# Gelu outputs in 160 places, the first feed-forward product of the next group beside all four row tiles of the second, a subtraction queued later

## The chip, the cores and the metric

One Trainium2 chip, all 8 NeuronCores. Each core runs the same program on its own half of the query rows of one of four sequences; the cores do not talk to each other. A core has the engines PE (TensorE, matmul), DVE (VectorE), ACT (ScalarE), POOL (GpSimd) and SP (SyncE, which here only issues DMA transfers). Each engine works through its own list of instructions in order and waits on semaphores that the others raise. The metric is device microseconds of the slowest core.

## What is computed

A transformer layer in "sandwich" form: x = x + LN(attention(LN(x))), then x = x + LN(ffn(LN(x))). The change touches the feed-forward part alone:

```python
h = einsum('bsd,df->bsf', x, w1) + b1          # d = 1024, f = 4096
h = float2fix(h, 8)                            # round to multiples of 1/256
h = pwlin_gelu_basic(h, 8, 8)                  # exact GELU at 33 points, linear between, rounded
out = einsum('bsf,fd->bsd', h, w2) + b2
return float2fix(out, 8)                       # then layer norm, then + x
```

## The kernel before

A core owns 2048 rows (16 row tiles of 128). It runs in stages: layer norm and transposes of x, attention per head pair, the output projection with two layer norms (its result, normalized and transposed, is `xl2T`), and then the feed-forward stage, which is the one that matters here.

The rows go through the feed-forward stage in four groups g of 512 rows (four row tiles tl). For a group there are two products:

- The first product. For each of 32 tiles ft of 128 hidden features, `f_mm` (L728) makes 8 matmuls of 512 columns into one of two PSUM banks `pF`, with a weight tile `w1s` that SP loads four tiles ahead. Then a chain of small steps turns the bank into rounded gelu values: `f_u` (ACT, L744) adds the bias and rounds, which frees the bank; `f_split` (DVE, L751) cuts the number into a table point and a remainder, `f_g` (ACT, two Gelu activations, L759), `f_d`, `f_m` and `f_y` (DVE) interpolate, and `f_hq` (ACT, L785) casts the result to bf16 into `hq`. `chain_step(n, g)` (L860) queues, in one go, the pieces of the chain that are due when tile n is through PE: the Gelus of tile n-1, the differences of n-2 and n-3, the cast of n-4 and the bias step of n. One call is a tick.
- The second product. For each row tile, `o_mm` (L797) makes 64 matmuls over all 32 hidden tiles, and two more for the bias, into one of two PSUM tiles `pO`: 66 matmuls. Four pieces follow it, put in the list `late` by `group2` and taken from it one a tick: `o_a` (DVE) rounds the result out of PSUM, `o_b` (DVE and POOL) makes the statistics of the layer norm and also queues on ACT the subtraction of the mean from the residual (L834, `ot` from `x2in`, 128x1024 elements) and on SP the load of the residual for two row tiles on, the third is empty, and `o_c` (DVE) multiplies, adds and stores.

`both` takes turns between two generators: four matmuls of the first product, four of the second. What may run beside what is set by the space in `hq`. It holds the gelu outputs of one group, 32 tiles of 512 columns, that is 128 places of 128 columns, one place for each (hidden tile, row tile). When row tile tl of the second product is done, one place of each hidden tile is free, 32 places, enough for 8 hidden tiles of the next group. `hq_free` holds, for a quarter of the hidden tiles, the row tile whose end frees its places. So the order on PE before, for each group, is: row tile 0 alone; row tiles 1, 2 and 3, each beside 8 hidden tiles of the next group; then the last 8 hidden tiles of the next group alone. `fin` queues the last four ticks of a group's chain. The first 32 hidden tiles of the program run alone ahead of that, and the four row tiles of the last group alone behind it.

The file is

Of the kernel before, what the change touches and what calls it, by code (L numbers as in the profile page):

```python
# [19 lines left out]
NP = 16  # L20
MYN = NP * 128
NG = 4
# [7 lines left out]
def build_nc():  # L30
# [28 lines left out]
    def put(eng, fn, after=(), inc=False):  # L59


        need = {}
        for tok in after:
            if tok is not None and tok[1] > max(seen[eng].get(tok[0], 0), need.get(tok[0], 0)):
                need[tok[0]] = tok[1]
        seen[eng].update(need)
        todo = list(need.items())
        for s, v in todo[:-1]:
            ops[eng].append(lambda io, s=s, v=v: io.wait_ge(semh[s], v))
        last = todo[-1] if todo else None  # L70
        tok = None
        if inc:
            cnt[own[eng]] += 1
            tok = (own[eng], cnt[own[eng]])

        def run(io, last=last, fn=fn, tok=tok):
            i = fn(io)
            if last:
                i.wait_op(semh[last[0]], last[1], "sem-ge")
            if tok:  # L80
                i.then_inc(semh[tok[0]], 1)
        ops[eng].append(run)
        return tok
# [16 lines left out]
    def sb(nm, cols, ty, at=None):  # L100

        size = cols * (2 if ty == BF16 else 4)
        if at is None:
            at = addr["at"]
            addr["at"] = (at + size + 31) // 32 * 32
        return nc.alloc_sbuf_tensor_at(nm, [128, cols], ty, offset=at)
# [53 lines left out]
    xl2 = [sb(f"xl2_{i}", D, BF16, R3 + (52 + 2 * i) * K) for i in range(2)]  # L160
    xm = [sb(f"xm{i}", D, F32, R3 + (56 + 4 * i) * K) for i in range(2)]

    hq = sb("hq", 32 * 512, BF16, R3 + 32 * K)
    x2in = [sb(f"x2in{i}", D, F32, R0 + 4 * i * K) for i in range(2)]
    osb = [sb(f"osb{i}", D, F32, R0 + (8 + 4 * i) * K) for i in range(2)]
    ot = [sb(f"ot{i}", D, F32, R0 + (16 + 4 * i) * K) for i in range(2)]
# [9 lines left out]
    with stk:  # L176
# [61 lines left out]
        def stats2(k, t, neg=False, eps=1e-5):  # L238
            t = put("vector", lambda io: io.bn_aggr(  # L239
                out=mv[k][:], in_=bst[k][:].rearrange("p (a b) -> p a b", b=6)), after=[t], inc=True)  # L240
            t = put("gpsimd", lambda io: io.tensor_scalar(  # L241
                out=rs[k][:, 1:2], in0=mv[k][:, 1:2], scalar1=eps, scalar2=None, op0=ALU.add),
                after=[t], inc=True)
            t = put("gpsimd", lambda io: io.tensor_tensor(
                out=rs[k][:, 0:1], in0=rs[k][:, 1:2], in1=nhalf[:], op=ALU.pow),
                after=[t, t_vset], inc=True)
            if neg:
                t2 = put("gpsimd", lambda io: io.tensor_scalar(
                    out=rs[k][:, 2:3], in0=mv[k][:, 0:1], scalar1=-1.0, scalar2=None, op0=ALU.mult),
                    inc=True)  # L250
                t = put("gpsimd", lambda io: io.tensor_tensor(  # L251
                    out=nm[k][:], in0=rs[k][:, 2:3], in1=rs[k][:, 0:1], op=ALU.mult),
                    after=[t2], inc=True)
            return t
# [322 lines left out]


        ctx3 = ctx[:].rearrange("p (t c) -> p t c", t=NP)
        xl2T3 = xl2T[:].rearrange("p (c n) -> p c n", c=8)  # L580
        pUfree = [t_ctx, t_ctx]
        un = {"i": 0}
        pWfree = [t_ctx] * 3
# [88 lines left out]
        def c_xte(j):  # L672
            u, tm = C[j, "xt"]
            te = put("scalar", lambda io: io.copy(
                out=xl2T3[:, :, j * 128:(j + 1) * 128],
                in_=pU[u][:].rearrange("p (c n) -> p c n", c=8)), after=[tm], inc=True)
            pUfree[u] = te
            t_x2T[j] = te
# [21 lines left out]
        t_c1v, t_c1s, t_c1t = ("v", cnt["v"]), ("s", cnt["s"]), ("t", cnt["t"])  # L700


        hqv = hq[:].rearrange("p (a b t c) -> p a b t c", a=8, b=4, t=4)

        def slot_of(g, ft):


            if g % 2 == 0:
                return hqv[:, ft % 8, ft // 8]
            return hqv[:, ft % 8, :, ft // 8]  # L710

        w1free = [t_c1t] * 4
        pFfree = [t_c1v, t_c1v]
        t_hq = {}
        hq_free = {(-1, 0): [t_c1s, t_c1t, t_x2s[NP - 2], t_x2s[NP - 1]]}
        w1n = {"i": 0}
        t_w1l = {}
        order = [(g, ft) for g in range(NG) for ft in range(32)]
# [9 lines left out]
        def f_mm(n):  # L728
            g, ft = order[n]
            b = n % 2  # L730
            t = None
            for c in range(8):
                t = put("tensor", lambda io, c=c: io.matmul(  # L733
                    pF[b][:], w1s[n % 4][:, c * 128:(c + 1) * 128], xl2T3[:, c, g * 512:(g + 1) * 512],
                    start=(c == 0), stop=(c == 7)),
                    after=[t_w1l[n], pFfree[b], t_x2T[4 * g + 3]] if c == 0 else (), inc=(c == 7))
                if c % 4 == 3 and c < 7:
                    yield
            w1free[n % 4] = t
            if n + 4 < len(order):  # L740
                w1_load(n + 4)
            F[n, "mm"] = t

        def f_u(n):  # L744
            ft, b, k = order[n][1], n % 2, n % 2
# [38 lines left out]

        def f_hq(n):  # L785
            g, ft = order[n]
            a = [F[n, "y"]] + hq_free.get((g - 1, ft // 8), [])
            src = cy[n % 2][:].rearrange("p (t c) -> p t c", t=4)
            t_hq[n] = put("scalar", lambda io: io.copy(out=slot_of(g, ft), in_=src), after=a, inc=True)  # L789

        t_x2l, x2infree, osbfree, otfree, pOfree = {}, [t_c1s] * 2, [t_c1s] * 2, [t_c1s] * 2, [t_c1v] * 2

# [4 lines left out]
        def o_mm(g, tl):  # L797
            j = 4 * g + tl
            b = j % 2
            t = None  # L800
            for ft in range(32):
                for hf in range(2):
                    put("tensor", lambda io, ft=ft, hf=hf: io.matmul(  # L803
                        pO[b][:, hf * 512:(hf + 1) * 512], slot_of(g, ft)[:, tl, :],
                        w2s[:, ft * 1024 + hf * 512:ft * 1024 + (hf + 1) * 512],
                        start=(ft == 0), stop=False),
                        after=[t_hq[32 * g + ft], pOfree[b], t_w2] if hf == 0 else ())
                if ft % 2 == 1:
                    yield
            for hf in range(2):  # L810
                t = put("tensor", lambda io, hf=hf: io.matmul(
                    pO[b][:, hf * 512:(hf + 1) * 512], ones[:], b2row[:, hf * 512:(hf + 1) * 512],
                    start=False, stop=True), inc=True)
            hq_free[g, tl] = [t]
            F[j, "o"] = t
            yield

        def o_a(j):
            b = j % 2
            t = None  # L820
            for hf in range(2):
                sl = slice(hf * 512, (hf + 1) * 512)
                t = put("vector", lambda io, sl=sl: io.tensor_scalar(
                    out=osb[b][:, sl], in0=pO[b][:, sl], scalar1=RMAGIC, scalar2=RMAGIC,
                    op0=ALU.add, op1=ALU.subtract), after=[F[j, "o"], osbfree[b]], inc=True)
            pOfree[b] = t
            F[j, "oa"] = t

        def o_b(j):
            b = j % 2  # L830
            k, tk = stats((osb[b][:, 0:512], osb[b][:, 512:1024]), [F[j, "oa"]])
            F[j, "ok"] = k
            F[j, "or"] = stats2(k, tk, neg=True, eps=1e-5 * 65536.0)
            F[j, "ox"] = put("scalar", lambda io: io.activation(  # L834
                out=ot[b][:], in_=x2in[b][:], func=AF.Identity, bias=nm[k][:], scale=1.0),
                after=[F[j, "or"], t_x2l[j], otfree[b]], inc=True)
            x2infree[b] = F[j, "ox"]
            if j + 2 < NP:
                x2_load(j + 2)
# [19 lines left out]

        def chain_step(n, g):  # L860

            has = lambda i: 0 <= i < len(order) and order[i][0] == g
            if has(n - 1):
                f_g(n - 1)
            if has(n - 2):
                f_d(n - 2)
            if has(n - 3):
                f_y(n - 3)
            if has(n - 2):
                f_m(n - 2)  # L870
            if has(n - 4):
                f_hq(n - 4)
            if has(n):
                f_u(n)
                f_split(n)
# [12 lines left out]
        def run(gen):  # L888
            for _ in gen:
                pass  # L890
# [14 lines left out]
        def group2(g, tl):  # L905
            yield from o_mm(g, tl)
            j = 4 * g + tl
            late.extend([lambda: o_a(j), lambda: o_b(j), lambda: None, lambda: o_c(j)])

        run(group1(0, range(32)))  # L910
        for g in range(NG):
            fin(32 * g + 31)
            run(group2(g, 0))
            for tl in range(1, 4):
                if g + 1 < NG:
                    both(group1(g + 1, range(8 * (tl - 1), 8 * tl)), group2(g, tl))
                else:
                    while late:
                        tick()
                    run(group2(g, tl))  # L920
            if g + 1 < NG:
                run(group1(g + 1, range(24, 32)))
        while late:
            tick()
        for s, v in otfree:
# [95 lines left out]
```

How the kernel before makes its waits and increments, by code:

```python
def build_nc():  # L30
# [28 lines left out]
    def put(eng, fn, after=(), inc=False):  # L59
        need = {}
        for tok in after:
            if tok is not None and tok[1] > max(seen[eng].get(tok[0], 0), need.get(tok[0], 0)):
                need[tok[0]] = tok[1]
        seen[eng].update(need)
        todo = list(need.items())
        for s, v in todo[:-1]:
            ops[eng].append(lambda io, s=s, v=v: io.wait_ge(semh[s], v))
        last = todo[-1] if todo else None
        tok = None
        if inc:
            cnt[own[eng]] += 1
            tok = (own[eng], cnt[own[eng]])
        def run(io, last=last, fn=fn, tok=tok):
            i = fn(io)
            if last:
                i.wait_op(semh[last[0]], last[1], "sem-ge")
            if tok:
                i.then_inc(semh[tok[0]], 1)
        ops[eng].append(run)
        return tok
# [1 line left out]
    def dma(eng, out, in_, sem, after=()):  # L85
        need = {}
        for tok in after:
            if tok is not None and tok[1] > max(seen[eng].get(tok[0], 0), need.get(tok[0], 0)):
                need[tok[0]] = tok[1]
        seen[eng].update(need)
        for s, v in need.items():
            ops[eng].append(lambda io, s=s, v=v: io.wait_ge(semh[s], v))
        cnt[sem] = cnt.get(sem, 0) + 16
        ops[eng].append(lambda io: io.dma_start(out=out, in_=in_).then_inc(semh[sem], 16))
        return (sem, cnt[sem])
# [827 lines left out]
            tick()  # L924
        for s, v in otfree:
            ops["sync"].append(lambda io, s=s, v=v: io.wait_ge(semh[s], v))
```

## Time and profile before

| | |
|---|---|
| median of 3 runs | 1371.27 us |
| lowest, highest | 1370.85, 1464.08 us |
| profiled execution, its time | 1370.57 us |
| its span on the slowest core (core 4) | 1369.0 us |
| spans of all 8 cores | 1363.9 to 1369.0 us |
| PE, DVE, ACT, POOL busy in the span | 86%, 56%, 74%, 11% |
| feed-forward stage, first matmul to the end | 830.5 to 1369.0 us |

A profile shows, for one execution, when each instruction ran on each engine and what ended an engine's idle time. A row of the timeline gives the start, the duration, the engine, the source line, the operation with the tile that it writes and those that it reads, how many instructions are merged (x8) and, in brackets, the idle time ahead of it and the instruction that ended it. Matmuls overlap in the array, so four matmuls that are shown as 1.03 us long start again after 0.86 us: the pace is read from starts. Some matmul records are missing from a trace, so x63 may stand for 64. The granted clock of PE stands in the tables by stretch, as a share of 2.4 GHz.

### The profile page before, as it was taken

The numbers are of one execution on the slowest core, as the hardware profiler recorded it, in microseconds if no ns is written. First come the engines' busy times: TensorE is split into PE (matmuls) and PEld (weight loads), VectorE is DVE, ScalarE is ACT, GpSimd is POOL, SyncE is SP. The second block draws the span as 40 slices with busy tenths as digits, with TensorE's granted clock in tenths as the row PEclk, the third lists the DMA queues.
The fourth block names the chain that finished last, engine by engine and source line by source line (L and its number), as shares of the span: only waits on it lengthen the run. The fifth ranks groups of instructions, "written<-read, shape, count | busy, mean of one in ns | idle before, by whom it ended". The sixth has DMA issues, their size and how long they took to land.

```text
span 1369.0 us, 27247 instructions; the slowest of 8 cores (1363.9 to 1369.0 us)
## 1 busy us (share of the span) xinstructions
PE 1180.0 (86%) x11209; PEld 644.8 (47%) x11328; DVE 770.1 (56%) x1697; ACT 1011.2 (74%) x1290; POOL 144.2 (11%) x341
## 2 busy tenths in 40 slices
PE   1788999999999999999878986679997997999797
PEld 1555565566555556655544542224443443444243
DVE  5993433333343333333322985995886787678842
ACT  1668989999998999989996886884665656566621
POOL 3540010100101000000100540000000010000000
PEclk9999999999999999999889998999999999999999
DMA  9773143423525331111691764332332333233301
GB/s 243 237 177 65 24 75 55 76 51 55 80 50 83 54 65 25 33 26 28 106 154 43 223 212 146 93 85 85 100 108 78 100 100 103 83 96 119 108 32 62
DMA packets 62728, 127.90 MB, mean 93 GB/s; under 512 B 9478, under 2 KB 26118, under 8 KB 61964
## 3 DMA queue, kind: packets, MB, share of 16 engines
q1 hardware_dynamic: 53756, 100.98, 25.3%
q0 software_dynamic: 8848, 25.17, 12.7%
q8 instruction: 89, 1.46, 0.5%
q14 instruction: 35, 0.29, 0.1%
HBM read 117.73 MB, written 25.17 MB: 104 GB/s over the span
## 4 chain that ended last, share of the span: by engine, by line
PE 49%; ACT 25%; DVE 17%; issue 3%; POOL 2%; SPq 2%; DMA 2%; DVEq 0%; ACTq 0%; POOLq 0%
PE pjb L314 11%; ACT P L423 10%; PE pO L803 9%; PE acc L447 7%; PE S L408 7%; PE pjb L346 6%; ACT cu L746 4%; PE pF L733 3%; ACT g L764 3%; PE pW L616 3%; ACT g L761 3%; DVE cs L753 3%; ACT hq L789 3%; DVE kst L324 2%; SPq L95 2%
## 5 line engine op out<-in xcount | busy, mean ns | idle before, releaser
L423 ACT ACTIVATE P<-S,biasT 128x1024 bf16<-128x1024 f32 (+3 forms) x640 | 580.3, 993 | 55.4 <-PE S L408 51.4
L733 PE MATMUL pF<-xl2T,w1s 128*128 128x512 bf16 x1005 | 258.1, 389 | 67.6 <-ACT cu L746 63.0
L803 PE MATMUL pO<-w2s,hq 128*128 128x512 bf16 x1004 | 243.6, 379 | 1.1
L447 PEld LDWEIGHTS acc<-V,P 128*128 128x128 bf16 x4352 | 167.8, 99 | 69.0 <-DVE ctx L466 21.7
L408 PE MATMUL S<-Q,K 64*128 64x512 bf16 (+3 forms) x1280 | 184.7, 358 | 16.0 <-ACT P L423 13.0
L447 PE MATMUL acc<-V,P 128*128 128x66 bf16 x4352 | 189.7, 195 | 7.2 <-DVE ctx L466 7.2
L733 PEld LDWEIGHTS pF<-xl2T,w1s 128*128 128x128 bf16 x1024 | 97.8, 100 | 205.9 <-ACT cu L746 88.8
L314 PE MATMUL pjb<-xlT,W 128*128 128x512 bf16 x609 | 162.0, 382 | 33.3 <-DVE V L363 15.6
L429 DVE TENSOR_TENSOR P<-P,mask 128x256 bf16<-128x256 bf16 x256 | 74.5, 292 | 153.7 <-ACT P L423 149.2
L803 PEld LDWEIGHTS pO<-w2s,hq 128*128 128x128 bf16 x1024 | 100.2, 98 | 120.8
L761 ACT ACTIVATE g<-cs 128x512 f32<-128x512 int32 x128 | 80.5, 629 | 67.6 <-DVE cs L753 67.5
L324 DVE CAST kst<-pjb 128x512 bf16<-128x512 f32 x84 | 57.9, 689 | 116.0 <-PE pjb L314 116.0
L753 DVE TENSOR_SCALAR cs<-cu 128x512 int32<-128x512 int32 x128 | 54.5, 426 | 114.7 <-ACT cu L746 114.7
L346 PE MATMUL pjb<-W,xlT 128*128 128x128 bf16 x1792 | 118.2, 220 | 0.7
L346 PEld LDWEIGHTS pjb<-W,xlT 128*128 128x128 bf16 x1792 | 100.3, 98 | 38.2 <-issue 17.2
L746 ACT ACTIVATE cu<-pF,b1s 128x512 int32<-128x512 f32 x128 | 86.8, 678 | 34.4 <-PE pF L733 34.4
L314 PEld LDWEIGHTS pjb<-xlT,W 128*128 128x128 bf16 x672 | 51.5, 97 | 123.0 <-issue 38.0
L241 POOL TENSOR_SCALAR rs<-mv 128x1 f32<-128x1 f32 x80 | 34.4, 430 | 657.7 <-DVE mv L239 657.4
L834 ACT ACTIVATE ot<-x2in,nm 128x1024 f32<-128x1024 f32 x16 | 18.4, 1147 | 107.5 <-POOL nm L251 107.5
L764 ACT ACTIVATE g<-cs,q 128x512 f32<-128x512 int32 x128 | 90.3, 706 | 0.0
L781 DVE SCALAR_TENSOR_TENSOR cy<-g,g 128x512 int32<-128x512 f32 x128 | 87.7, 685 | 0.4
L775 DVE SCALAR_TENSOR_TENSOR g<-cr,g 128x512 f32<-128x512 int32 x128 | 87.6, 685 | 0.1
(78 smaller groups left out, 1070.3 us busy)
## 6 DMA issues: line engine op xcount, KB each, us to landing
w1s<-w1bf SPq DMA_DIRECT2D x128, 256.0 KB, 2.7
xst<-x_full SPq DMA_DIRECT2D x32, 512.0 KB, 9.3
K<-kst SPq DMA_DIRECT2D x128, 64.0 KB, 2.0
Q<-kst SPq DMA_DIRECT2D x128, 64.0 KB, 2.0
w1bf<-w POOLq DMA_DIRECT2D x32, 256.0 KB, 4.1
w2s<-w POOLq DMA_DIRECT2D x8, 1024.0 KB, 30.4
xin<-x_full SPq DMA_DIRECT2D x16, 512.0 KB, 5.1
x2scr<-x SPq DMA_DIRECT2D x16, 512.0 KB, 3.6
```

Source lines behind the costliest of these rows:

```text
L314: t = put("tensor", lambda io, c=c: io.matmul(pj[b][:], Wb[pb][w][:, c * 128:(c + 1) * 128], xlT3[:, c, col:col + 512], start=(c == 0), st ...
L346: t = put("tensor", lambda io, c=c, i=i, col=col: io.matmul(pj[b][:, i * 128:(i + 1) * 128], xlT3[:, c, col:col + 128], Wb[pb][2][:, c * 1 ...
L408: t = put("tensor", lambda io, o=o, r0=r0: io.matmul(S[s][:, o * 512 + c0:(o + 1) * 512], K2[pb][hh][r0:r0 + 64, j * 128:(j + 1) * 128], Q ...
L423: t = put("scalar", lambda io: io.activation(out=P3[:, :, c0:512], in_=S[s][:].rearrange("p (o c) -> p o c", o=2)[:, :, c0:512], func=AF.E ...
L447: io.matmul(acc[:, q * 66:(q + 1) * 66], P[p][:, o * 512 + q * 128:o * 512 + (q + 1) * 128], zv[:, o, j, hh, :], start=st, stop=sp, skip_g ...
L733: t = put("tensor", lambda io, c=c: io.matmul(pF[b][:], w1s[n % 4][:, c * 128:(c + 1) * 128], xl2T3[:, c, g * 512:(g + 1) * 512], start=(c ...
L746: F[n, "u"] = put("scalar", lambda io: io.activation(out=cu[k][:], in_=pF[b][:], func=AF.Identity, bias=b1s[:, ft:ft + 1], scale=256.0), a ...
L753: F[n, "s"] = put("vector", lambda io: io.tensor_scalar(out=cs[k][:], in0=cu[u][:], scalar1=-64, scalar2=None, op0=ALU.bitwise_and), after ...
L761: put("scalar", lambda io: io.activation(out=g0[kg][:], in_=cs[k][:], func=AF.Gelu, bias=0.0, scale=1.0 / 256), after=[F[n, "s"], F.get((n ...
L764: F[n, "g"] = put("scalar", lambda io: io.activation(out=g1[kg][:], in_=cs[k][:], func=AF.Gelu, bias=q25[:], scale=1.0 / 256), inc=True)
L781: F[n, "y"] = put("vector", lambda io: io.scalar_tensor_tensor(out=cy[n % 2][:], in0=g0[k][:], scalar=256.0, in1=g1[k][:], op0=ALU.mult, o ...
L803: put("tensor", lambda io, ft=ft, hf=hf: io.matmul(pO[b][:, hf * 512:(hf + 1) * 512], slot_of(g, ft)[:, tl, :], w2s[:, ft * 1024 + hf * 51 ...
```

## The change

- `hq` grows from 128 to 160 places (40 x 512 columns). The 8 KB more per partition lie ahead of the old ones, over the last quarter of `xl2T`; `xl2T` is now laid out by groups with group 0 last, so that what lies under the new places is read only by the first product of group 0. A function `place(g, ft)` gives each hidden tile of each group its four places (first place, distance between them), in a scheme that comes round in four groups. The four places of a tile stand next to each other, or 4 or 32 places apart; before they stood next to each other or 4 apart.
- `left` takes the part of `hq_free`: quarter 0 of group 1 waits for the last matmul of the first product of group 0, the other quarter 0s for row tile 3 two groups back, and quarter q for row tile q-1 of the group before.
- With a fifth more places, the first product of group g+1 is run beside all four row tiles of the second product of g, 8 hidden tiles to each. Row tile 0 no longer runs alone, nor do hidden tiles 24 to 31. The chain of ticks runs on over the groups' borders, and `fin` is called once, ahead of the last group.
- The subtraction on ACT and the load of the residual that follows it are taken out of `o_b` into `o_x`, which is queued two ticks later, with `o_c` one tick behind it (`late` has five pieces, was four).

```diff
-    hq = sb("hq", 32 * 512, BF16, R3 + 32 * K)
+    hq = sb("hq", 40 * 512, BF16, R3 + 24 * K)
...
-                out=xl2T3[:, :, j * 128:(j + 1) * 128],
+                out=xl2T4[:, NG - 1 - j // 4, :, (j % 4) * 128:(j % 4 + 1) * 128],
...
-            if g % 2 == 0:
-                return hqv[:, ft % 8, ft // 8]
-            return hqv[:, ft % 8, :, ft // 8]
+        places = hq[:].rearrange("p (s c) -> p s c", c=128)
+
+        def place(g, ft):
+
+            q, i = ft // 8, ft % 8
+            c, h = i // 2, i % 2
+            if g == 0:
+                return 32 * (q + 1) + 4 * i, 1
+            if g == 1:
+                return (4 * i, 1) if q == 0 else (32 + 4 * i + q - 1, 32)
+            if g == 2:
+                if q == 0:
+                    return 32 + 4 * i + 3, 32
+                return (32 * q + 16 * h + c if c < 3 else 16 * h + q - 1), 4
+            if q == 0:
+                return (128 + 16 * h + c if c < 3 else 16 * h + 3), 4
+            return (4 * (4 * h + q - 1) + c, 32) if c < 3 else (32 * q + 16 * h + 3, 4)
+
+        def slots_of(g, ft):
+            a, d = place(g, ft)
+            return places[:, a:a + 3 * d + 1:d, :]
...
             F[n, "mm"] = t
+            if n == 31:
+                left[1, 0] = [t]
...
-            a = [F[n, "y"]] + hq_free.get((g - 1, ft // 8), [])
+            a = [F[n, "y"]] + left.get((g, ft // 8), [])
...
-            hq_free[g, tl] = [t]
+            if tl < 3:
+                left[g + 1, tl + 1] = [t]
+            else:
+                left[g + 2, 0] = [t]
...
             F[j, "or"] = stats2(k, tk, neg=True, eps=1e-5 * 65536.0)
+
+        def o_x(j):
+            b, k = j % 2, F[j, "ok"]
             F[j, "ox"] = put("scalar", lambda io: io.activation(
...
-            late.extend([lambda: o_a(j), lambda: o_b(j), lambda: None, lambda: o_c(j)])
+            late.extend([lambda: o_a(j), lambda: o_b(j), lambda: None, lambda: o_x(j), lambda: o_c(j)])
...
         for g in range(NG):
-            fin(32 * g + 31)
-            run(group2(g, 0))
-            for tl in range(1, 4):
+            if g + 1 == NG:
+                fin(32 * g + 31)
+            for tl in range(4):
                 if g + 1 < NG:
-                    both(group1(g + 1, range(8 * (tl - 1), 8 * tl)), group2(g, tl))
+                    both(group1(g + 1, range(8 * tl, 8 * tl + 8)), group2(g, tl))
...
-            if g + 1 < NG:
-                run(group1(g + 1, range(24, 32)))
```

PE, at the end of the first product of group 0, where the second product begins. The kernel before (a row is the line, the operation, the tile written and those read; x64 are 64 matmuls in a row):

```order
L733 MATMUL pF0<-xl2T_123,w1s2_143 128x512 x8
L733 MATMUL pF1<-xl2T_123,w1s3_144 128x512 x8
L803 MATMUL pO0<-w2s_121,hq_134 128x512 x64
L811 MATMUL pO0<-b2row_51,ones_52 128x512 x2
L733 MATMUL pF0<-xl2T_123,w1s0_141 128x512 x4
L803 MATMUL pO1<-w2s_121,hq_134 128x512 x4
```

The same place after the change:

```order
L755 MATMUL pF0<-xl2T_123,w1s2_143 128x512 x8
L755 MATMUL pF1<-xl2T_123,w1s3_144 128x512 x8
L755 MATMUL pF0<-xl2T_123,w1s0_141 128x512 x4
L827 MATMUL pO0<-w2s_121,hq_134 128x512 x4
L755 MATMUL pF0<-xl2T_123,w1s0_141 128x512 x4
L827 MATMUL pO0<-w2s_121,hq_134 128x512 x4
```

The block of 64 matmuls of row tile 0 is gone; its matmuls stand in fours between those of the next group's first product, as the other row tiles' did before. At the far end of a group the eight rows "L733 ... x8" that stood ahead of each such block are gone in the same way.

ACT, beside a row tile of group 0, from the bias step `cu` of the tick in which `o_b` is queued. Before:

```order
L746 ACTIVATE cu1_146<-pF1,b1s_49 128x512
L834 ACTIVATE ot1_140<-x2in1_136,nm1_68 128x1024
L761 ACTIVATE g0_1_155<-cs2_149 128x512
L764 ACTIVATE g1_1_159<-cs2_149,q25_54 128x512
L789 CAST hq_134<-cy0_162 128x4x128
L746 ACTIVATE cu0_145<-pF0,b1s_49 128x512
```

After, from the same tick:

```order
L770 ACTIVATE cu1_146<-pF1,b1s_49 128x512
L785 ACTIVATE g0_1_155<-cs1_148 128x512
L788 ACTIVATE g1_1_159<-cs1_148,q25_54 128x512
L813 CAST hq_134<-cy0_162 128x4x128
L770 ACTIVATE cu0_145<-pF0,b1s_49 128x512
L785 ACTIVATE g0_2_156<-cs2_149 128x512
L788 ACTIVATE g1_2_160<-cs2_149,q25_54 128x512
L813 CAST hq_134<-cy1_163 128x4x128
L770 ACTIVATE cu1_146<-pF1,b1s_49 128x512
L864 ACTIVATE ot1_140<-x2in1_136,nm1_68 128x1024
```

The subtraction `ot` stood right behind the bias step of the tick that queues the statistics it needs; now two bias steps, four Gelus and two casts stand between.

## Rows read from the trace of the kernel before

**Rows 1.** Page, costliest groups: busy us, mean ns | idle before, what ended it.
```profile
L733 PE MATMUL pF<-xl2T,w1s 128*128 128x512 bf16 x1005 | 258.1, 389 | 67.6 <-ACT cu L746 63.0
L834 ACT ACTIVATE ot<-x2in,nm 128x1024 f32<-128x1024 f32 x16 | 18.4, 1147 | 107.5 <-POOL nm L251 107.5
```
**Rows 2.** Table by stretch: start:end length, busy PE, PEld, DVE, ACT, POOL, PEclk, DMA.
```profile
960.80:990.00 29.20, 27.99 (x129) 12.57 (x130) 23.71 (x46) 19.43 (x34) 1.84 (x4) 1.00 0.33 107
1019.40:1045.60 26.20, 16.28 (x64) 6.31 (x64) 21.14 (x41) 16.99 (x30) 1.84 (x4) 0.87 0.39 120
```
**Rows 3.** Timeline of PE, end of first product, row tile 0 alone, first mixed.
```profile
915.90 1.90 PE L733 MATMUL pF<-xl2T,w1s 128*128 128x512 bf16 x7 [0.93 <-ACT cu L746]
917.63 13.98 PE L803 MATMUL pO<-w2s,hq 128*128 128x512 bf16 x63
...
931.88 1.03 PE L733 MATMUL pF<-xl2T,w1s 128*128 128x512 bf16 x4
```
**Rows 4.** Timeline of PE, one mixed row tile, its wait, start of the next.
```profile
960.61 1.03 PE L733 MATMUL pF<-xl2T,w1s 128*128 128x512 bf16 x4
...
973.55 1.03 PE L803 MATMUL pO<-w2s,hq 128*128 128x512 bf16 x4
975.69 1.04 PE L733 MATMUL pF<-xl2T,w1s 128*128 128x512 bf16 x4 [1.11 <-ACT cu L746]
...
989.95 1.03 PE L733 MATMUL pF<-xl2T,w1s 128*128 128x512 bf16 x4
```
**Rows 5.** Timeline of PE, last 8 hidden tiles alone; start of the last group.
```profile
1019.37 5.46 PE L733 MATMUL pF<-xl2T,w1s 128*128 128x512 bf16 x24
...
1034.53 2.74 PE L733 MATMUL pF<-xl2T,w1s 128*128 128x512 bf16 x6 [6.87 <-ACT cu L746]
...
1045.60 13.98 PE L803 MATMUL pO<-w2s,hq 128*128 128x512 bf16 x63
...
1301.73 13.98 PE L803 MATMUL pO<-w2s,hq 128*128 128x512 bf16 x63
```
**Rows 6.** Timeline of all engines, around the wait of Rows 4.
```profile
966.85 0.69 ACT L746 ACTIVATE cu<-pF,b1s 128x512 int32<-128x512 f32 x1 [0.52 <-PE pF L733]
...
969.78 0.21 DVE L239 BATCH_NORM_AGGREGATE mv<-bst 128x2 f32<-128x12 f32 x1
...
971.98 0.19 POOL L251 TENSOR_TENSOR nm<-rs 128x1 f32<-128x1 f32 x1
972.26 1.15 ACT L834 ACTIVATE ot<-x2in,nm 128x1024 f32<-128x1024 f32 x1 [4.73 <-POOL nm L251]
...
974.96 0.68 ACT L746 ACTIVATE cu<-pF,b1s 128x512 int32<-128x512 f32 x1
```
**Rows 7.** Groups of DVE instructions, mixed stretch 932 to 1018 us: busy, mean ns.
```profile
L823 DVE TENSOR_SCALAR osb<-pO 128x512 f32<-128x512 f32 x6 | 3.8, 683 | 0.0
L843 DVE SCALAR_TENSOR_TENSOR ot<-osb,rs,ot 128x1024 f32<-128x1024 f32 x3 | 3.8, 1279 | 0.0
L234 DVE BATCH_NORM_STATS2 bst<-osb 128x6 f32<-128x512 f32 x3 | 2.1, 687 | 0.0
L235 DVE BATCH_NORM_STATS2 bst<-osb 128x6 f32<-128x512 f32 x3 | 2.0, 677 | 0.0
```
**Rows 8.** Groups of ACT copies by shape, whole span: busy, mean ns.
```profile
L789 ACT CAST hq<-cy 128x512 bf16<-128x512 int32 x128 | 76.8, 603 | 7.4 <-DVE cy L781 7.4
L282 ACT COPY xlT<-pT 128x1024 bf16<-128x1024 bf16 x32 | 31.9, 1017 | 46.7 <-PE pT L277 46.7
L606 ACT COPY ctxT<-pU 128x1024 bf16<-128x1024 bf16 x16 | 16.1, 1011 | 8.2 <-PE pU L595 8.2
```
**Rows 9.** Table by stretch for all cores; lines of core 0 (columns as Rows 2).
```profile
1217.00:1245.00 28.00, 26.83 (x125) 12.04 (x124) 22.93 (x45) 18.58 (x31) 1.84 (x4) 1.00 0.35 113
1246.00:1275.00 29.00, 27.80 (x125) 12.24 (x124) 23.67 (x47) 19.40 (x33) 1.84 (x4) 0.97 0.34 109
```
**Rows 10.** Timeline of ACT, the last cast of the program.
```profile
1310.83 0.62 ACT L789 CAST hq<-cy 128x512 bf16<-128x512 int32 x1 [0.78 <-DVE cy L781]
```

More of the change, by code:

```diff
@@ L579, in build_nc @@
         ctx3 = ctx[:].rearrange("p (t c) -> p t c", t=NP)
-        xl2T3 = xl2T[:].rearrange("p (c n) -> p c n", c=8)
+        xl2T4 = xl2T[:].rearrange("p (g c n) -> p g c n", g=NG, c=8)
         pUfree = [t_ctx, t_ctx]
@@ L700, in build_nc, with slot_of @@
         t_c1v, t_c1s, t_c1t = ("v", cnt["v"]), ("s", cnt["s"]), ("t", cnt["t"])
-        hqv = hq[:].rearrange("p (a b t c) -> p a b t c", a=8, b=4, t=4)
-        def slot_of(g, ft):
-            if g % 2 == 0:
-                return hqv[:, ft % 8, ft // 8]
-            return hqv[:, ft % 8, :, ft // 8]
+        places = hq[:].rearrange("p (s c) -> p s c", c=128)
[16 more added lines that the diff above has]
+            return places[:, a:a + 3 * d + 1:d, :]
+        def slot_of(g, ft, tl):
+            a, d = place(g, ft)
+            return places[:, a + tl * d, :]
         w1free = [t_c1t] * 4
@@ L714, in build_nc @@
         t_hq = {}
-        hq_free = {(-1, 0): [t_c1s, t_c1t, t_x2s[NP - 2], t_x2s[NP - 1]]}
+        left = {(0, 0): [t_c1s, t_c1t, t_x2s[NP - 2], t_x2s[NP - 1]]}
         w1n = {"i": 0}
@@ L733, in f_mm @@
                 t = put("tensor", lambda io, c=c: io.matmul(
-                    pF[b][:], w1s[n % 4][:, c * 128:(c + 1) * 128], xl2T3[:, c, g * 512:(g + 1) * 512],
+                    pF[b][:], w1s[n % 4][:, c * 128:(c + 1) * 128], xl2T4[:, NG - 1 - g, c, :],
                     start=(c == 0), stop=(c == 7)),
@@ L786, in f_hq @@
             g, ft = order[n]
-            a = [F[n, "y"]] + hq_free.get((g - 1, ft // 8), [])
+            a = [F[n, "y"]] + left.get((g, ft // 8), [])
             src = cy[n % 2][:].rearrange("p (t c) -> p t c", t=4)
-            t_hq[n] = put("scalar", lambda io: io.copy(out=slot_of(g, ft), in_=src), after=a, inc=True)
+            t_hq[n] = put("scalar", lambda io: io.copy(out=slots_of(g, ft), in_=src), after=a, inc=True)
         t_x2l, x2infree, osbfree, otfree, pOfree = {}, [t_c1s] * 2, [t_c1s] * 2, [t_c1s] * 2, [t_c1v] * 2
@@ L803, in o_mm @@
                     put("tensor", lambda io, ft=ft, hf=hf: io.matmul(
-                        pO[b][:, hf * 512:(hf + 1) * 512], slot_of(g, ft)[:, tl, :],
+                        pO[b][:, hf * 512:(hf + 1) * 512], slot_of(g, ft, tl),
                         w2s[:, ft * 1024 + hf * 512:ft * 1024 + (hf + 1) * 512],
@@ L860, in chain_step @@
         def chain_step(n, g):
-            has = lambda i: 0 <= i < len(order) and order[i][0] == g
+            has = lambda i: 0 <= i < len(order)
             if has(n - 1):
```

## The prediction

> **What bounds the kernel now.** I read the page first: its costliest groups say that the first product's matmuls lost 67.6 us of idle time, 63.0 of it waiting for ACT's bias step, and that ACT waited 107.5 us for POOL ahead of 16 subtractions [rows 1]. Since the change touches only the feed-forward stage, I then took the table by stretch and the timeline of PE from 830 us on, and cut the stage where the order on PE changes.
>
> There are three kinds of stretch. Where the two products take turns, PE is the bound: in a row tile of 29.20 us it is busy 27.99, DVE 23.71, ACT 19.43 [rows 2]. Where the first product runs alone, the chain behind it is the bound: every tile's matmuls last 1.90 us and are followed by 0.93 us of waiting for the bias step, a loop of 2.83 us through ACT and DVE [rows 3]. Where row tile 0 runs alone, PE is the bound and ACT and DVE run dry after the chain is drained: 931.88 - 917.63 = 14.25 us for 66 matmuls, 0.216 each [rows 3].
>
> From the start of row tile 0 of group 0 to that of the last group are 1301.73 - 917.63 = 384.10 us [rows 3, 5]. That is the stretch the change rewrites. It holds:
> - 3 row tiles alone, 3 x 14.25 = 42.75;
> - 3 times 8 hidden tiles alone, 1045.60 - 1019.37 = 26.23 each [rows 5], 78.69;
> - 9 mixed row tiles, the rest: 262.66, or 29.18 each.
>
> A mixed row tile without a wait is 16 turns of eight matmuls. Fifteen pieces of four take 973.55 - 960.61 = 12.94 us, 0.863 a piece [rows 4]; 32 pieces and the two bias matmuls (0.43) make 28.04 us. So 29.18 - 28.04 = 1.14 us a row tile is lost to the wait that Rows 4 show (1.11 idle). Its cause stands on ACT: the subtraction is queued right behind the bias step, in the tick that only begins its statistics. Those end on DVE at 969.99, POOL's last piece at 972.17, and ACT stands still for 4.73 us with the Gelus and the next bias step queued behind; that bias step starts at 974.96, where the one before it started at 966.85 [rows 6].
>
> **The change, part by part.** *The new order on PE.* The matmuls are the same, 24 x 8 + 3 x 66 more of them are mixed. Twelve mixed row tiles take the place of the three kinds: 12 x 28.04 = 336.48 us if nothing waits. What is saved is PE's idle time in the stretches of the first product alone (26.23 against 64 x 0.216 = 13.8 each) and the waits; none of it is less work.
>
> *The entry.* The first mixed tile comes straight behind a stretch that ACT bounds, so it waits once more for its bank: 915.90 + 1.90 + 0.93 = 918.73 instead of 917.63, + 1.10 us [rows 3]. From there a tick gives PE 3.45 us and the loop needs 2.83, so ACT catches up within a few tiles.
>
> *The subtraction, two ticks later.* How much lateness PE forgives: the late bias step was due a tick after the one before, at 966.85 + 3.45 = 970.30, and came 4.66 us late; PE lost 975.69 - 973.55 - 0.86 = 1.28 us. So 3.4 us are free [rows 4, 6]. With two ticks (6.9 us) between statistics and subtraction, POOL's part, 972.17 - 969.99 = 2.2 us, is over when ACT gets there, and only the work counts. Taken end to end, which is the upper bound, a row tile asks of the loop 8 x 2.83 = 22.64, plus two roundings 1.37, statistics 0.69 + 0.68 + 0.21 = 1.58, subtraction 1.15, last step 1.28: 28.02 us [rows 1, 6, 7]. PE's 28.04 hides even that. Within the row tile the lateness adds up to (0.75 + 0.96 - 0.62 + 0.53 + 0.66) = 2.3 us at most, under the 3.4. The lower bound is no lateness, since DVE is idle part of each loop. I take zero wait; the dear end is that the waits stay as they are, 12 x 1.14 = 13.7 us. If the cover were gone (the pieces beside a first product alone), they would cost their full 5.4 us, as in Rows 5.
>
> *Places.* 50 of the 128 casts now write four pieces that lie 32 places (8 KB) apart; no cast did before. The nearest row: ACT's copy to `xlT` writes eight pieces 8 KB apart in 1017 ns, that to `ctxT` writes one piece of the same size in 1011 [rows 8]. I take zero. The new waits in `left` have air: the first cast of a quarter is queued four ticks, 13.8 us, after the row tile that frees its places has ended. The second product reads hidden tile 31 in its last turn, 25.9 us after it begins, and the cast of that tile is queued at 13.8.
>
> *SP.* The residual's load now waits for the later subtraction, and the next weight tile is queued behind it. It is held until about one tick after its bank is free, and is needed three ticks (10 us) after. Zero.
>
> *The last group.* Before it, one `fin` remains. Its last cast ended 1310.83 + 0.62 - 1301.73 = 9.7 us after row tile 0 began [rows 5, 10]; PE reads that tile 62 matmuls in, at 13.4 us. The pieces of the row tile before are now queued behind `fin`, so the rounding that frees its PSUM ends at about 9.7 + 1.4 = 11.1 us, and PE wants it at 14.25. Hidden by 3 us; without that cover it would cost what is over. The rest of the tail is the same, as is all before 917.63.
>
> **Sum.** 384.10 - 336.48 - 1.10 = 46.5 us less. The profiled execution took 1370.57 us (its span 1369.0 and 1.6 around it), 0.7 under the median of 1371.27. 1370.57 - 46.5 = 1324.0 us.
>
> **The rivals.** *The waits stay (1338 us).* Against me: DVE's end-to-end bound equals PE's time almost exactly, so a little more latency between the engines than the rows hold would leave ACT late at every row tile. Price: up to 13.7 us, if each row tile loses what it loses now; it decides from where the loop needs over 28.04 us a row tile, or is over 3.4 us late once. For me: in Rows 6 ACT waits for PE (0.52) after eight ticks that began 4.66 us late, so the loop does gain on PE.
>
> *The clock falls (slower than before).* PE was never left without pause for 336 us in this stage; the change fills just the stretches in which it idled. Should the granted clock sink there, the 336.5 us grow. Break-even is a mean clock of 336.5 / (336.5 + 46.5) = 0.88 in that stretch, and 0.82 makes it 2% slower (about 1398 us). What a lower clock looks like is in Rows 5: behind a 6.87 us wait six matmuls take 2.74 us, the 1.2 GHz level, and that stretch has a mean of 0.87 [rows 2]. Against it: with all eight cores in mixed row tiles the granted clock is 1.00, and 0.97 in one stretch of core 0 [rows 2, 9], that is 0.9 us lost in 29.
>
> The Trainium skill (TensorE: Matmul & The Clock Gate, Part 1, the peak-current limiter) has a rule that would bring this about: once three cores of a die run dense matmuls, the die goes to 13/16 of the clock. By that figure, an estimate, the stretch would take 414 us and the kernel 1402. The trace disagrees in these mixed stretches of 28 us on eight cores, with 1.00; that a stretch of 336 us would do the same is not shown.
>
> *A cast or a wait on places is dearer than its row.* It would have to cost 0.9 us on each of 50 casts to eat the gain; I give it no case of its own.
>
> **How the numbers follow.** Forecast, waits gone within some 4 us: 0.84. Waits stay in part or whole, 1328 to 1338: 0.11. Clock falls: 0.04. Something better than the sum, such as shorter stages ahead: 0.01. The range 1320 to 1338 holds the first two, and its upper end is the dear bound of the waits; the likeliest case alone is 1320 to 1328. A measurement tells about 2% from no change: under 1343.8 us is faster, over 1398.7 slower. Both first cases are faster; of the clock's 0.04 half ends within 2% and half beyond. With a margin for what no row shows: faster 0.93, same 0.04, slower 0.03.
>
> **What would show it.** The timeline of PE should have no stretch of the first product alone after 919 us and four row tiles alone from about 1255 us. From first matmul to first matmul a mixed row tile should take 28.0 us; if it takes 29.2, the subtraction's delay did not help. The wait of ACT's `ot` for POOL should vanish but for the last four row tiles and the one before them, and the first product's wait for ACT should shrink to the first 32 hidden tiles (0.93 a tile, at most 30 us) and 1.1 at the entry. The granted clock should be 1.00 from 919 to 1255. Casts should stay at 0.60 us. A wait of ACT's cast for a PE matmul, or of SP in front of a weight tile, would prove me wrong.

## The result, and the profile after

The changed kernel takes 1324.09 us (median of 4 runs, 1322.57 to 1325.23). Set against the kernel before it is 0.9657 of its time, with a 95% interval of 0.9633 to 0.968: 3.4% faster, where 1324.0 was forecast. The kernel before, run beside it once more, has a median of 1410.28 over four runs, two of which were disturbed (1449 and 1464 us); such runs are left out of this ratio and of every time given below, and its other two lie at 1371.

The profiled execution took 1322.57 us, with a span of 1321.0 on core 0 (before, the slowest was core 4). The page shows where time was won: the first product's matmuls waited 67.6 us before [rows 1] and wait 30.8 now.

```profile
L755 PE MATMUL pF<-xl2T,w1s 128*128 128x512 bf16 x1004 | 256.8, 381 | 30.8 <-ACT cu L770 26.5
```

The timeline of PE, from the last tiles of the first product of group 0 (answering [rows 3]) through the ends of mixed row tiles (the two bias matmuls, answering [rows 4]) to the start of the last group (answering [rows 5]):

```profile
914.21 1.90 PE L755 MATMUL pF<-xl2T,w1s 128*128 128x512 bf16 x7 [0.93 <-ACT cu L770]
917.04 1.04 PE L755 MATMUL pF<-xl2T,w1s 128*128 128x512 bf16 x4 [0.93 <-ACT cu L770]
917.92 1.03 PE L827 MATMUL pO<-w2s,hq 128*128 128x512 bf16 x4
...
944.68 0.59 PE L835 MATMUL pO<-b2row,ones 128*128 128x512 bf16 x2
972.74 0.59 PE L835 MATMUL pO<-b2row,ones 128*128 128x512 bf16 x2
...
1253.32 0.59 PE L835 MATMUL pO<-b2row,ones 128*128 128x512 bf16 x2
1253.75 13.98 PE L827 MATMUL pO<-w2s,hq 128*128 128x512 bf16 x63
```

The 0.93 us of waiting at 917.04 is the entry; behind it no row of the twelve mixed row tiles has a wait. They end 28.06 us apart, (1253.32 - 944.68) / 11. The whole stretch, from 1.10 us before 917.04 to 1253.75, is 337.8 us and was 384.10: 46.3 us less. The other 1.7 us of the 48.0 between the spans lie ahead of 916 us, where the change touches only the layout of `xl2T` and two different cores are compared; the tail behind 1253.75 is 67.25 us and was 67.27.

Who waited for whom from 917 to 1255 us (engine and line, for whom, us in total, times, longest; POOL, which stands idle between the row tiles' statistics, is left out):

```profile
ACT g L785 <- DVE cs L777: 54.8, 87, 1.1
DVE cs L777 <- ACT cu L770: 49.0, 65, 1.3
ACT cu L770 <- PE pF L755: 36.2, 70, 1.0
PEld pF L755 <- ACT cu L770: 1.4, 1, 1.4
PE pF L755 <- ACT cu L770: 0.9, 1, 0.9
```

The direction of the wait has turned: ACT waits for PE 70 times, 36.2 us, and PE for ACT once, at the entry. ACT's wait for POOL ahead of the subtraction, 107.5 us over 16 in the whole program before [rows 1] and 58.9 over 12 in this stretch, is gone from it. The 51.7 us over 5 that are left lie behind 1255 us, with the last group.

Around a subtraction, answering [rows 6]:

```profile
1094.58 0.21 DVE L239 BATCH_NORM_AGGREGATE mv<-bst 128x2 f32<-128x12 f32 x1
...
1095.10 0.69 ACT L770 ACTIVATE cu<-pF,b1s 128x512 int32<-128x512 f32 x1 [0.30 <-PE pF L755]
...
1097.34 0.53 POOL L251 TENSOR_TENSOR nm<-rs 128x1 f32<-128x1 f32 x1
...
1098.58 0.68 ACT L770 ACTIVATE cu<-pF,b1s 128x512 int32<-128x512 f32 x1
1099.16 1.14 ACT L864 ACTIVATE ot<-x2in,nm 128x1024 f32<-128x1024 f32 x1
```

POOL is done at 1097.87 and the subtraction runs at 1099.16 with no wait. The two bias steps ahead of it are 3.48 us apart and the one behind it starts at 1102.01, 3.43 us later: all are a tick of PE apart.

### The profile page after: what moved, and what is told of

The parts are those of the page before. It is cut to its first block, busy times and chain, and to the rows that moved or that the text cites. A ratio compares the mean times of both kernels' runs of the same rounds, so it can differ in the third digit from the quotient of the medians.

```text
span 1321.0 us, 27248 instructions; the slowest of 8 cores (1319.3 to 1321.0 us)
## 1 busy us (share of the span) xinstructions
PE 1166.6 (88%) x11209; PEld 642.9 (49%) x11328; DVE 769.1 (58%) x1697; ACT 1016.6 (77%) x1290; POOL 153.2 (12%) x341
## 4 chain that ended last, share of the span: by engine, by line
PE 65%; ACT 17%; DVE 12%; issue 3%; DMA 2%; SPq 2%; POOL 1%; DVEq 0%; POOLq 0%; ACTq 0%
PE pO L827 17%; PE pF L755 13%; PE pjb L314 11%; ACT P L423 11%; PE acc L447 7%; PE S L408 7%; PE pjb L346 6%; PE pW L616 2%; DVE kst L324 2%; SPq L95 1%; DVE xl L270 1%; DVE bst L234 1%; DVE bst L235 1%; ACT cu L770 1%; ACT g L788 1%
## 5 line engine op out<-in xcount | busy, mean ns | idle before, releaser
L755 PE MATMUL pF<-xl2T,w1s 128*128 128x512 bf16 x1004 | 256.8, 381 | 30.8 <-ACT cu L770 26.5
L827 PE MATMUL pO<-w2s,hq 128*128 128x512 bf16 x1002 | 250.4, 379 | 1.2
L793 DVE TENSOR_TENSOR g<-g,g 128x512 f32<-128x512 f32 x128 | 87.1, 680 | 0.0
```

The costliest lines, as they stand in the source:

```text
L755: t = put("tensor", lambda io, c=c: io.matmul(pF[b][:], w1s[n % 4][:, c * 128:(c + 1) * 128], xl2T4[:, NG - 1 - g, c, :], start=(c == 0), ...
L793: F[n, "d"] = put("vector", lambda io: io.tensor_tensor(out=g1[k][:], in0=g1[k][:], in1=g0[k][:], op=ALU.subtract), after=[F[n, "g"]], inc ...
L827: put("tensor", lambda io, ft=ft, hf=hf: io.matmul(pO[b][:, hf * 512:(hf + 1) * 512], slot_of(g, ft, tl), w2s[:, ft * 1024 + hf * 512:ft * ...
```

## Experiments

Each kernel ran beside the kernel before, and each ratio is to that one.

**e1, the spreading alone.** The subtraction goes back into the tick of the statistics.

```diff
-            late.extend([lambda: o_a(j), lambda: o_b(j), lambda: None, lambda: o_x(j), lambda: o_c(j)])
+            late.extend([lambda: o_a(j), lambda: (o_b(j), o_x(j)), lambda: None, lambda: o_c(j)])
```

> The change without the later subtraction: the first product is spread over all four row tiles, but the subtraction is queued on ACT in the tick of the statistics again. Theory of the prediction: a mixed row tile loses to this wait what it lost before, 1.14 us; eleven of the twelve mixed row tiles have such pieces beside them, so 1324 + 11 x 1.14 = 1337 us, mixed row tiles 29.2 us apart, and ACT's wait of some 4.7 us ahead of the subtraction back. Rival: the waits came from the lateness that the stretches of the first product alone left behind, and vanish with them: 1324 to 1326 us, row tiles 28.06 apart.

Measured: 1338.7 and 1339.2 us, ratio 0.975 (0.966 to 0.984, which leaves open whether it is 2% faster than before). From PE's timeline and the waits of the stretch:

```profile
1005.21 0.59 PE L835 MATMUL pO<-b2row,ones 128*128 128x512 bf16 x2
...
1020.80 1.04 PE L755 MATMUL pF<-xl2T,w1s 128*128 128x512 bf16 x4 [1.18 <-ACT cu L770]
...
1034.62 0.59 PE L835 MATMUL pO<-b2row,ones 128*128 128x512 bf16 x2
```
```profile
ACT ot L864 <- POOL nm L251: 52.7, 11, 4.8
PE pF L755 <- ACT cu L770: 13.8, 12, 1.2
```

The wait is back in every row tile that has pieces beside it, eleven of them (the twelfth wait of PE is the entry), and the row tiles are 29.41 us apart. 11 x (29.41 - 28.06) = 14.9 us, which is the distance to the changed kernel. The rival falls: the wait does not come from the stretches that spreading removes.

**e2, the later subtraction alone.** The kernel before, with `o_x` taken out of `o_b` and the same five pieces in `late`; 128 places, the old order on PE.

> The kernel before with the subtraction queued two ticks later, and nothing else. Theory: the nine mixed row tiles go from 29.18 to 28.04, 10.3 us less; in the three stretches of the first product alone ACT no longer stands for 5.4 us, but the pieces' own work is on the loop, 22.64 plus 2 to 4 us, so 25 to 26.5 against 26.23: 0 to 4 us less. 1357 to 1361 us. Rival: the two edits need each other, since the alone stretches leave the chain late: mixed row tiles stay near 29 and the time within 3 us of before.

Measured: 1343.0 to 1344.8 us, ratio 0.9785 (0.972 to 0.985, which again leaves the 2% open). That is 26 us, twice what I expected, and neither theory's number. PE around the 8 hidden tiles that run alone:

```profile
1014.68 5.34 PE L733 MATMUL pF<-xl2T,w1s 128*128 128x512 bf16 x24
1020.18 1.90 PE L733 MATMUL pF<-xl2T,w1s 128*128 128x512 bf16 x8 [0.16 <-ACT cu L746]
...
1027.72 1.90 PE L733 MATMUL pF<-xl2T,w1s 128*128 128x512 bf16 x8 [1.97 <-ACT cu L746]
...
1035.55 13.98 PE L803 MATMUL pO<-w2s,hq 128*128 128x512 bf16 x63
```

The mixed row tiles went to 28.06, as expected (10 us). The miss is the stretch alone: 1035.55 - 1014.68 = 20.87 us, not 25 to 26.5. I had priced it as a loop that begins with nothing in hand. It begins with what PE had let ACT gain in the mixed tiles, so 24 matmuls run without a wait. That start was there before as well [rows 5], so it shows why my price was too dear and not where the gain lies. The gain is ACT's standstill ahead of the subtraction, which in the kernel before stood inside this stretch:

```profile
1031.11 1.15 ACT L834 ACTIVATE ot<-x2in,nm 128x1024 f32<-128x1024 f32 x1 [5.40 <-POOL nm L251]
...
1033.80 0.68 ACT L746 ACTIVATE cu<-pF,b1s 128x512 int32<-128x512 f32 x1
...
1036.63 0.68 ACT L746 ACTIVATE cu<-pF,b1s 128x512 int32<-128x512 f32 x1
...
1039.46 0.68 ACT L746 ACTIVATE cu<-pF,b1s 128x512 int32<-128x512 f32 x1
```

26.23 - 5.40 = 20.83, against 20.87 measured: net, the standstill went through to PE in full. The granted clock, which fell after this wait (0.87 over the stretch [rows 2]) and is 1.00 over the same stretch of e2, is not the cause: after the wait ACT's bias steps came 2.83 us apart, the pace of the loop, and none of them waited for the slower matmuls. 3 x (26.23 - 20.87) = 16.1 us, and 10 from the mixed ones, make the 26.

**e3, one tick instead of two.**

```diff
-            late.extend([lambda: o_a(j), lambda: o_b(j), lambda: None, lambda: o_x(j), lambda: o_c(j)])
+            late.extend([lambda: o_a(j), lambda: o_b(j), lambda: o_x(j), lambda: o_c(j)])
```

> The changed kernel with the subtraction one tick behind the statistics, not two. After the change POOL's part took 3.0 us (1094.88 to 1097.87), so ACT should wait some 2 us ahead of the subtraction. Theory: PE forgives 3.4 us of lateness, so nothing is lost: 1322 to 1326 us, row tiles 28.06 us apart, with ACT waiting for POOL about 11 x 2 us. Rival: DVE's end-to-end bound (28.02 against 28.04) is the truth, the loop has no air, and what ACT waits goes through to PE: up to 11 x 2 = 22 us, 1346 us.

Measured: 1324.8 to 1325.1 us, ratio 0.9648. From the waits of the stretch:

```profile
ACT ot L864 <- POOL nm L251: 24.4, 11, 2.2
ACT cu L770 <- PE pF L755: 16.6, 37, 1.0
PE pF L755 <- ACT cu L770: 0.9, 1, 0.9
```

ACT waits 2.2 us at each subtraction and PE does not notice. Together with e1 this brackets what PE forgives: a standstill of 2.2 us on ACT costs nothing, one of 4.8 costs 1.2 to 1.35. The 3.4 us that the prediction read from Rows 4 and 6 fits.

**e4 and e5, more work on DVE.** Into the ticks of each row tile, two (e4) or eight (e5) times (the calls, in the list `late`, are left out):

```diff
+        def dummy():
+            dm[0] = put("vector", lambda io: io.scalar_tensor_tensor(
+                out=spare[:], in0=w2s[:, 0:512], scalar=1.0, in1=w2s[:, 512:1024], op0=ALU.mult, op1=ALU.add),
+                after=[t_w2, dm[0]], inc=True)
...
```

> The changed kernel with two more DVE instructions in every row tile of the second product but the first (a multiply and add over 128x512 into a tile that nobody reads, 0.69 us, 0.6 from start to start), in the third and sixth tick: it computes nothing that is used. Theory: the air in a mixed row tile is what DVE waits for ACT in the changed kernel, 44.1 us over 11 row tiles, 4.0 each, so 1.2 us more cost nothing: 1322 to 1326 us, row tiles 28.06 apart. Rival: the end-to-end bound of the prediction, 28.02 of 28.04, is near the truth: 11 x 1.2 = 13 us, 1337 us.

> The same with eight such instructions a row tile, one in each tick, 4.8 us; what they compute is not used. Theory: 4.0 us of air are used up, and what is over goes to PE: 11 x 0.8 = 9 us, up to 20 where the ticks with a piece of the layer norm stack up: 1333 to 1344 us, row tiles 28.9 to 29.9 apart. Rival by the end-to-end bound: all of it goes to PE, 11 x 4.8 = 53 us, 1377 us.

Measured: e4 1324.0 and 1325.5 us, no loss, and the row tiles stay 28.06 us apart; e5 1326.2 and 1326.5 us, some 2 us lost. In e5, DVE's idle time in the stretch and, from PE's timeline, the first and the third of the four waits behind the entry:

```profile
L778 DVE TENSOR_SCALAR cs<-cu 128x512 int32<-128x512 int32 x87 | 36.2, 416 | 2.2 <-ACT cu L771 2.2
```
```profile
1159.77 1.04 PE L756 MATMUL pF<-xl2T,w1s 128*128 128x512 bf16 x4 [0.16 <-ACT cu L771]
...
1198.55 0.59 PE L836 MATMUL pO<-b2row,ones 128*128 128x512 bf16 x2
...
1216.60 1.04 PE L756 MATMUL pF<-xl2T,w1s 128*128 128x512 bf16 x4 [0.18 <-ACT cu L771]
...
1226.97 0.59 PE L836 MATMUL pO<-b2row,ones 128*128 128x512 bf16 x2
```

With eight, DVE has next to no air left (2.2 us over 308), and the last four row tiles are 28.40 to 28.42 us long. So DVE's own work in a row tile of the changed kernel is some 28.42 - 8 x 0.60 = 23.6 us, and its air 4.4. The end-to-end bound of the prediction (28.02) was far too dear. That the stretch lost less than the 9 us I expected has two reasons that the rows show: the excess is 0.36 us a row tile, not 0.8, and for the first eight row tiles it is paid out of what PE forgives, so that behind the entry PE waits for the first time at 1159.77. From the entry to the end of the last mixed row tile e5 is 1.4 us longer than the changed kernel; its tail is 1.3 us longer too, as the last group's pieces carry the added work as well.

**e6, the Gelus a tick later.** In `chain_step`, the Gelus take tile n-2 and all that follows moves with them; `fin` makes five ticks.

```diff
-            if has(n - 1):
-                f_g(n - 1)
-            if has(n - 2):
-                f_d(n - 2)
+            if has(n - 2):
+                f_g(n - 2)
+            if has(n - 3):
+                f_d(n - 3)
...
```

> The changed kernel with the Gelus and all that follows them queued a tick later in the chain (Gelus of tile n-2 where the bias step is that of n). Theory: alone, the first product runs in a loop of 2.83 us because ACT's Gelu waits 0.49 us for DVE's cut of the same bias step; a tick later that wait is gone and DVE's own five steps bound it, about 2.57: 32 x 0.26 = 8 us less, 1316 us; the mixed row tiles stay at 28.06. Rival: the loop is PE's bank handing over (two banks), which this does not touch: 1324 us, tiles still 2.83 us apart.

Measured: 1311.6 to 1312.5 us, ratio 0.9554 (0.949 to 0.962): 12 us faster than the changed kernel, and the fastest here. PE, the first product alone:

```profile
902.01 1.90 PE L755 MATMUL pF<-xl2T,w1s 128*128 128x512 bf16 x8 [0.58 <-ACT cu L770]
904.49 1.90 PE L755 MATMUL pF<-xl2T,w1s 128*128 128x512 bf16 x8 [0.58 <-ACT cu L770]
```

The loop is 2.48 us instead of 2.83, 32 x 0.35 = 11 us. DVE is busy for all of the time there (65.00 us of the 65.00 from 842 to 907), so its five steps bound it; I had added them up to 2.57. The rival falls: the two PSUM banks did not set the 2.83.

**e7, the remainder on POOL.** On top of e6, the second half of the cut leaves DVE.

```diff
-            F[n, "r"] = put("vector", lambda io: io.tensor_scalar(
-                out=cr[kr][:], in0=cu[u][:], scalar1=63, scalar2=None, op0=ALU.bitwise_and), inc=True)
+            F[n, "r"] = put("gpsimd", lambda io: io.tensor_tensor(
+                out=cr[kr][:], in0=cu[u][:], in1=cs[k][:], op=ALU.subtract),
+                after=[F[n, "s"], F.get((n - 4, "m"))], inc=True)
...
```

The steps that write over a bank of `cu` or `cs` also wait for POOL's piece or the first half of the cut; that is left out here.

> The kernel with the Gelus a tick later (e6), where the remainder (the second half of the cut) is made on POOL instead of DVE, as the number less its table point. Theory: the first product alone is bound by DVE's five steps, 2.48 us a tile as e6 showed; with four steps it is 2.14, and ACT's own 2.34 bounds it: 32 x 0.14 = 4.5 us less than e6, 1308 us. Rival: POOL's part is dearer than its row of 128x1 pieces can tell (these went from 0.24 to 0.80 us beside a busy DVE), takes over 2.5 us a tile or holds DVE up, and the first product alone becomes slower than in e6: 1320 us or more.

Measured: 1331.0 to 1332.3 us, ratio 0.9715 (0.970 to 0.973), 19 us slower than e6. The groups of the first product alone, 850 to 905 us:

```profile
L806 DVE SCALAR_TENSOR_TENSOR cy<-g,g 128x512 int32<-128x512 f32 x18 | 31.6, 1757 | 0.0
L780 POOL TENSOR_TENSOR cr<-cu,cs 128x512 int32<-128x512 int32 x17 | 28.1, 1651 | 26.7 <-DVE cs L777 26.7
```

POOL's piece takes 1.65 us, which by itself would fit. But the DVE step that runs beside it takes 1.76 us where it took 0.68 in e6, and the loop is 3.22 us. DVE is busy for all of the 55 us, so it is not the added waits that make the loop longer: DVE is held up, as the rival said.

## Where the prediction held and which step of it failed, point by point

The time and the range held. That forecast and median agree to 0.1 us is luck, as the four runs spread over 2.7. The step that failed is the price of the loop under "The subtraction, two ticks later". The prediction laid ACT's and DVE's work end to end, 28.02 us a row tile against PE's 28.04, and let lateness grow to 2.3 us; the runs show 23.6 us of work on DVE, which bounds the loop once its air is used up (e5), and 0.03 us of lateness. The sum took zero wait and not this bound, so the miss did not reach the time: it reached the chance of the rival and what was expected of e2.

- **What bounds each stretch: right.** PE in the mixed row tiles, the chain where the first product runs alone. The 28.04 us of a mixed row tile, built from fifteen pieces of four matmuls, came out as 28.06 twelve times.
- **The sum: right.** 46.5 us was forecast for the stretch, 46.3 was measured; entry 1.10 as said.
- **The subtraction's delay: right in effect, its price wrong.** No row tile waits. POOL's part is 1097.87 - 1094.79 = 3.1 us, not 2.2; two ticks cover that, and with one the 2.2 us that ACT waits cost PE nothing (e3). The lateness that I let grow to 2.3 us is 0.03, since the pieces of DVE fit into time in which it waited anyway. The bound of 28.02 against PE's 28.04 looked like a close call and was none: 23.6 (e5). With it the case that the waits stay deserved less than 0.11.
- **Where the gain comes from: told too simply.** The prediction put the 12.4 us that each stretch alone took beyond PE's pace down to the chain, and called them idle time; PE was busy for 16.28 us there [rows 2] and not 13.8, and part of the difference was slower matmuls, which cost nothing by themselves (e2). e2 shows that 5.4 of the 12.4 were the subtraction's wait, which costs there in full, and 1.1 to 1.3 in a mixed row tile. The prediction had read these 5.4 in Rows 5, but used them only for the case that the cover was gone. So the two edits overlap: alone they bring 26 (e2) and 32 us (e1), together 46. What spreading adds on top of the later subtraction is 3 x (14.25 + 20.87 - 28.06) - 1.1 = 20 us, as measured, 1344 to 1324.
- **Places: right.** (The 32 new places are a quarter more than 128, not the fifth that the text ahead of the prediction says.) The casts take 600 to 620 ns with all three distances, and none waited for a matmul:

```profile
L813 ACT CAST hq<-cy x128: 600/602/620, 842.2 to 1258.6; 128x512 bf16<-128x512 int32 x128
```

- **SP: right.** In the stretch SP waited for the subtraction 11 times, 1.4 us at most, and no matmul waited for a weight tile.
- **The last group: right, with more air than said.** The last cast ends 1258.58 + 0.62 - 1253.75 = 5.5 us after the row tile begins, not 9.7, as its chain began while PE was still on the mixed row tile. The rounding that frees the PSUM tile is done at 1259.74, 6 us in, and wanted at 14.25:

```profile
1258.46 1.28 DVE L850 TENSOR_SCALAR osb<-pO 128x512 f32<-128x512 f32 x2
```

- **The clock: the rival did not come.** In the table by stretch, all cores, the line of core 1:

```profile
917.00:1253.00 336.00, 336.00 (x1558) 152.34 (x1557) 286.78 (x551) 244.72 (x400) 30.17 (x44) 1.00 0.35 107
```

PE is busy for all of the 336 us on six cores and for 334.3 and 334.4 on cores 0 and 6, whose traces lack some matmul records, and the granted clock is 1.00 on each of the eight. (Before, 0.97 stood in one mixed row tile of each of the cores 0 to 3, not of core 0 alone.) The limit of 13/16 of which the Trainium skill speaks (TensorE: Matmul & The Clock Gate, Part 1) does not show in this profiled execution.

## What to carry to other kernels

Read how late a producer may be before the bounding engine notices (the due time by its pace against the time it came, less what it lost), and compare waits with that, not with zero: 2.2 us cost nothing here and 4.8 cost 1.3. A wait that is nearly hidden in a stretch that PE bounds may cost in full in the next stretch, so what an edit brings depends on the order: here the spreading brought 32 us first and 20 second, the later subtraction 26 first and 15 second. Where a loop runs through two engines and back within one tile, queueing the consumer one tile later can take the round trip out and leave the busier engine's own work, as in e6.

## What the hardware showed that I had not expected

Two of POOL's four tiny pieces (128x1) take longer beside a working DVE. The third took 0.24 us in the mixed stretch before and takes 0.80 now, and the fourth went from 0.19 to 0.53; the rows of the third, before and after:

```profile
L248 POOL TENSOR_SCALAR rs<-mv 128x1 f32<-128x1 f32 x3 | 0.7, 236 | 0.3
```
```profile
L248 POOL TENSOR_SCALAR rs<-mv 128x1 f32<-128x1 f32 x11 | 8.8, 802 | 0.9
```

Before, DVE stood idle while these two ran, since ACT was waiting for them. That DVE is busy is not the whole of it: in e5, where DVE pauses least, the third took 1.07 us and the fourth 0.27, so it seems to matter what DVE runs at that moment; this was not tried. The other way round it is far dearer: beside POOL's subtraction of 128x512 a DVE step of two inputs went from 0.68 to 1.76 us (e7). The Trainium skill (SBUF — State Buffer, "SBUF: two separate sides") says that DVE and GpSimd share a pair of ports as a lock that is held for a whole instruction, and that a DVE operation with two SBUF inputs takes part in it; the durations of e7 agree with that, 1.65 us of POOL's turning into 1.1 more for DVE. That the ports are the cause was not tried apart from it.
